# Second layer's 1024x1024 product: tile pairs by Strassen's seven block products with sums carried in PSUM

### What does this kernel compute?

```python
y  = einsum('bct,bcd->bdt', x, W_cond[itok0])            # 64x64 mix of the channels
x1 = x + y @ W_base.T + b_base + 2 * moe_lora(y)         # 8 experts, top 2, rank 16
r   = x1 @ base_weight.T + base_bias                     # 1024 x 1024, the product that is changed
r  += (x1 @ A[itok1].T) @ B[itok1].T                     # LoRA, rank 16, one adapter for each batch
q   = fp8_e4m3(r / s_in)
out = x1 + (q @ fp8_e4m3(w / s_w)) * (s_in * s_w) + bias
```

### What was edited?

Tiles 8 to 63 of layer 1 are taken in pairs. A pair's turned x1 is a 2x2 matrix of blocks (two tiles x two halves of the contracted dimension), the weight one of 2x2 blocks of 512x512. Their product is made of seven block products in place of eight, in the variant of Strassen's scheme whose sums share terms: three operands are halves of the tiles, four are sums of halves (VectorE), and four weight blocks are sums of weight blocks, which POOL makes and splits during layer 0 and stores to HBM; they are loaded into the place of other buffers of layer 1. A block product is 4 blocks of rows x 3 = 12 multiplies of 512 columns. Partial sums go on in PSUM: ScalarE copies one bank to another as the start of a further product, and takes a bank's value at one moment (`snap`) that VectorE later adds to another bank (`mix`). Operands have four slots of high and low parts in place of one pair of tiles. The LoRA A weights are spread by ScalarE in place of POOL from tile 12 on, POOL adds the bias to the residual in two halves and in place, in the output buffer, the rounded value goes straight to its last buffer, and loops over the tiles are written out. The first eight tiles keep the old product.

The core of the diff (new lines; the loads, stores and the last pair are left out):

```diff
+KH = KC // 2
+SUM_TILES = 3 * KH
+PLAIN = 8
+PAIRS = (TILES - PLAIN) // 2
+OPERANDS = 7
+SLOTS = 4
...
+        bank_h = bank_y[:, 2, 0:P]
+        bank_11, bank_21, bank_12, bank_22 = bank_g[:, 0, :], bank_g[:, 1, :], bank_g[:, 2, :], bank_y[:, 3, :]
...
+            def sum_tile(n):
+                return s_even[:, :] if n % OPERANDS in (1, 3) else bank_t[:, :]
+            def slot(n):
+                return (n + 2) % SLOTS
...
+            plain_h = {0: (0, 0), 4: (0, 1), 6: (1, 1)}
+            sums_before = {1: 1, 2: 2, 3: 3, 5: 4}
+            def sums_to(n):
+                return 4 * (n // OPERANDS) + sums_before[n % OPERANDS]
+            def source(n):
+                tile, h = plain_h[n % OPERANDS]
+                return PLAIN + 2 * (n // OPERANDS) + tile, h
+            def slot_free(engine, n):
+                if n in (2, 3):
+                    engine.wait_ge(st_used[n - 2], TILES + PLAIN)
+                elif n >= SLOTS:
+                    engine.wait_ge(product_ps, n - SLOTS + 1)
+            def weights(n):
+                kh, cols = slice(0, KH), slice(0, HALF)
+                i = n % OPERANDS
+                if i in (0, 4, 3):
+                    kh = slice(0, KH) if i == 0 else slice(KH, KC)
+                    cols = slice(HALF, D) if i == 3 else slice(0, HALF)
+                    return w1h_k[:, kh, cols], w1l_k[:, kh, cols]
+                if i == 6:
+                    return w1h_k[:, kh, HALF:D], w1l_k[:, kh, HALF:D]
+                m = {1: 0, 2: 1, 5: 2}[i]
+                return t1h[:, m], t1l[:, m]
...
+                def make_sum(k, i):
+                    if i == 0:
+                        pool.wait_ge(pool_loaded[1], 16 * (raw_before[1] + k + 1))
+                        if k >= 1:
+                            pool.wait_ge(sum_lo, 4 * k)
+                        to, plus, minus = w_sum[:, :], raw[:, 1, :], block(k, 0)
+                    elif i == 1:
+                        pool.wait_ge(sum_lo, 4 * k + 1)
+                        to, plus, minus = w_sum[:, :], block(k, 1), w_sum[:, :]
+                    elif i == 2:
+                        to, plus, minus = raw[:, 1, :], block(k, 1), raw[:, 1, :]
+                    else:
+                        pool.wait_ge(sum_lo, 4 * k + 2)
+                        to, plus, minus = w_sum[:, :], block(k, 2), w_sum[:, :]
+                    pool.tensor_tensor(to, plus, minus, ALU.subtract).then_inc(sum_made, 1)
...
+                def residual(t):
+                    pool.wait_ge(x1_loaded[t % 2], 16 * (t // 2 + 1))
+                    for h in range(2):
+                        half = slice(h * HALF, (h + 1) * HALF)
+                        last = pool.tensor_tensor(obuf[:, t % 2, half], obuf[:, t % 2, half], bias2_sb[:, half], ALU.add)
+                    last.then_inc(x1b_done, 1)
...
+                def high(n):
+                    if n >= OPERANDS * PAIRS:
+                        return
+                    if n % OPERANDS in plain_h:
+                        t, h = source(n)
+                        act.wait_ge(turned_loaded[t % QUAD], 16 * (t // QUAD + 1))
+                        slot_free(act, n)
+                        act.activation(blocked(slots_h[slot(n)]), in_blocks(xq(t), h), ACT.Copy).then_inc(op_hi, 1)
+                    else:
+                        act.wait_ge(sum_done, sums_to(n))
+                        slot_free(act, n)
+                        act.activation(slots_h[slot(n)], sum_tile(n), ACT.Copy).then_inc(op_hi, 1)
...
+                def seed_21(p):
+                    act.wait_ge(product_ps, OPERANDS * p + 1)
+                    act.wait_ge(val_done[0 if p else 1], PLAIN + 2 * p)
+                    act.activation(bank_21, bank_11, ACT.Copy).then_inc(seeded, 1)
+                def seed_22(p):
+                    act.wait_ge(product_ps, OPERANDS * p + 2)
+                    if p >= 1:
+                        act.wait_ge(mixed, 2 * p)
+                    act.activation(bank_22, bank_12, ACT.Copy).then_inc(seeded, 1)
+                def snap(t):
+                    m = t - PLAIN
+                    act.wait_ge(product_ps, OPERANDS * (m // 2) + (6 if m % 2 else 3))
+                    act.wait_ge(rounded_done, t - 1)
+                    act.activation(val[t % 2][:, HALF:D], bank_21, ACT.Copy, scale=inv_in[:, :]).then_inc(snapped, 1)
+                def pair(p):
+                    n, a, b = OPERANDS * p, PLAIN + 2 * p, PLAIN + 2 * p + 1
+                    seed_21(p)
+                    high(n + 4)
+                    seed_22(p)
+                    high(n + 5)
+                    snap(a)
+                    high(n + 6)
+                    high(n + 7)
+                    left(a)
+                    high(n + 8)
+                    if b + QUAD < TILES:
+                        fill_slot(a + QUAD)
+                        fill_slot(b + QUAD)
+                    snap(b)
+                    if p < PAIRS - 1:
+                        high(n + 9)
+                        left(b)
+                        high(n + 10)
...
+                def low(n):
+                    if n >= OPERANDS * PAIRS:
+                        return
+                    hi, lo = slots_h[slot(n)], slots_l[slot(n)]
+                    dve.wait_ge(op_hi, n + 1)
+                    if n % OPERANDS in plain_h:
+                        t, h = source(n)
+                        dve.tensor_tensor(blocked(lo), in_blocks(xq(t), h), blocked(hi), ALU.subtract)\
+                           .then_inc(op_lo, 1)
+                    else:
+                        dve.tensor_tensor(lo, sum_tile(n), hi, ALU.subtract).then_inc(op_lo, 1)
+                def operand_sum(n):
+                    if n >= OPERANDS * PAIRS:
+                        return
+                    p, i = divmod(n, OPERANDS)
+                    a, b = PLAIN + 2 * p, PLAIN + 2 * p + 1
+                    to = blocked(sum_tile(n))
+                    if i == 1:
+                        dve.wait_ge(turned_loaded[b % QUAD], 16 * (b // QUAD + 1))
+                        x, y, op = in_blocks(xq(b), 0), in_blocks(xq(b), 1), ALU.add
+                    elif i == 2:
+                        dve.wait_ge(turned_loaded[a % QUAD], 16 * (a // QUAD + 1))
+                        dve.wait_ge(sum_done, 4 * p + 1)
+                        x, y, op = blocked(sum_tile(n - 1)), in_blocks(xq(a), 0), ALU.subtract
+                    elif i == 3:
+                        dve.wait_ge(op_hi, n)
+                        dve.wait_ge(sum_done, 4 * p + 2)
+                        dve.wait_ge(op_lo, n - 1)
+                        x, y, op = in_blocks(xq(a), 1), blocked(sum_tile(n - 1)), ALU.subtract
+                    else:
+                        x, y, op = in_blocks(xq(a), 0), in_blocks(xq(b), 0), ALU.subtract
+                    if i == 5 or (i != 3 and p >= 1):
+                        dve.wait_ge(op_lo, n - {1: 4, 2: 3, 5: 2}[i])
+                    dve.tensor_tensor(to, x, y, op).then_inc(sum_done, 1)
+                def mix(t):
+                    m = t - PLAIN
+                    bank = bank_22 if m % 2 else bank_12
+                    right = val[t % 2][:, HALF:D]
+                    dve.wait_ge(snapped, m + 1)
+                    dve.wait_ge(lora_ps, 2 * m + (2 if m % 2 else 1))
+                    dve.scalar_tensor_tensor(right, bank, inv_in[:, :], right, ALU.mult, ALU.add).then_inc(mixed, 1)
...
+                def pair(p):
+                    n, a, b = OPERANDS * p, PLAIN + 2 * p, PLAIN + 2 * p + 1
+                    operand_sum(n + 3)
+                    low(n + 2)
+                    if p >= 1:
+                        mix(b - 2)
+                    low(n + 3)
+                    quantize_tile(b - 2)
+                    stack_h(a)
+                    low(n + 4)
+                    operand_sum(n + 5)
+                    low(n + 5)
+                    finish(a - 2, bank_f)
+                    low(n + 6)
+                    low(n + 7)
+                    operand_sum(n + 8)
+                    mix(a)
+                    if p < PAIRS - 1:
+                        quantize_tile(a)
+                        stack_h(b)
+                        operand_sum(n + 9)
+                        low(n + 8)
+                        finish(b - 2, bank_f)
...
+                def product(n, to, fresh, cols=slice(0, HALF)):
+                    pe.wait_ge(op_lo, n + 1)
+                    hi, lo = slots_h[slot(n)], slots_l[slot(n)]
+                    wh, wl = weights(n)
+                    for k in range(KH):
+                        rows = slice(k * P, (k + 1) * P)
+                        pe.matmul(to, hi[:, rows], wh[:, k, cols], start=(fresh and k == 0), stop=False,
+                                  skip_group_check=not fresh)
+                        pe.matmul(to, hi[:, rows], wl[:, k, cols], start=False, stop=False,
+                                  skip_group_check=not fresh)
```

(220 more changed lines are left out.)

493 lines of the change are left out of this document (286 added, 207 removed).

### Where does the old version spend its time?

The page is one execution under the profiler, slowest core; times in us unless marked ns, Lnnn a source line. Parts: engine busy times, 40 slices in busy tenths (PEclk is TensorE's granted clock), DMA queues, the critical chain, the costliest instruction groups (busy, mean ns, idle before and its releaser), DMA issues.

```text
span 1964.6 us, 35995 instructions
## 1 busy us (share of the span) xinstructions
PE 1955.5 (100%) x12527; PEld 1658.5 (84%) x12527; DVE 1372.0 (70%) x3312; ACT 348.5 (18%) x836; POOL 423.9 (22%) x310
## 2 busy tenths in 40 slices
PE   8999999999999999999999999999999999999999
PEld 7999999999999999999977777777777777777776
DVE  7676666687787877866666667666675666766667
ACT  4111111112121221111111111111111111111111
POOL 2345501101111111011122112221122211222111
PEclk9999999999999999999999999999999999999999
DMA  7554433343334333433465555445554445544543
GB/s 231 178 175 130 147 114 98 98 131 117 107 116 119 119 106 113 132 102 99 136 190 156 159 159 158 150 148 155 159 157 150 147 156 158 157 151 146 157 135 94
DMA packets 206891, 275.56 MB, mean 140 GB/s; under 512 B 97638, under 2 KB 153960, under 8 KB 206828
## 3 DMA queue, kind: packets, MB, share of 16 engines
q1 hardware_dynamic: 206252, 274.08, 45.7%
q10 hardware_dynamic: 576, 0.80, 0.1%
HBM read 153.15 MB, written 104.87 MB: 131 GB/s over the span
## 4 chain that ended last, share of the span: by engine, by line
PE 98%; SPq 1%; DMA 0%; DVE 0%; issue 0%; ACT 0%; DVEq 0%
PE bank_g L1136 14%; PE bank_g L1137 13%; PE bank_g L1138 13%; PE bank_g L1210 12%; PE bank_g L1212 12%; PE bank_g L1211 12%; PE bank_y L1235 11%; PE bank_y L1117 3%; PE bank_g L1167 2%; PE bank_g L1168 2%; PE bank_g L1166 2%; PE bank_g L1226 2%; PE bank_g L1262 2%; DMA wq<-b 0%; SPq L368 0%; PE bank_y L1244 0%
## 5 line engine op out<-in xcount | busy, mean ns | idle before, releaser
L1136 PE MATMUL bank_g<-w0h,st_h 128*128 128x384 f32 (+1 forms) x1536 | 521.3, 339 | 1.9 <-DMA wpair<-wc 1.1
L1137 PE MATMUL bank_g<-w0l,st_h 128*128 128x384 f32 (+1 forms) x1536 | 516.1, 336 | 0.0
L1138 PE MATMUL bank_g<-w0h,st_l 128*128 128x384 f32 (+1 forms) x1536 | 515.5, 336 | 0.0
L1210 PE MATMUL bank_g<-w1h,st_h 128*128 128x512 f32 (+1 forms) x1032 | 412.9, 400 | 0.0
L1212 PE MATMUL bank_g<-w1h,st_l 128*128 128x512 f32 (+1 forms) x1032 | 400.9, 388 | 0.0
L1211 PE MATMUL bank_g<-w1l,st_h 128*128 128x512 f32 (+1 forms) x1032 | 399.8, 387 | 0.0
L1136 PEld LDWEIGHTS bank_g<-w0h,st_h 128*128 128x128 f32 x1536 | 288.2, 188 | 17.3 <-issue 15.1
L627 POOL TENSOR_TENSOR ring<-ring,b_base_sb 128x1024 f32<-128x1024 f32 x63 | 150.4, 2403 | 646.1 <-PE bank_y L1117 608.8
L1137 PEld LDWEIGHTS bank_g<-w0l,st_h 128*128 128x128 f32 x1536 | 288.4, 188 | 0.0
L1138 PEld LDWEIGHTS bank_g<-w0h,st_l 128*128 128x128 f32 x1536 | 288.2, 188 | 0.0
L1210 PEld LDWEIGHTS bank_g<-w1h,st_h 128*128 128x128 f32 x1032 | 193.9, 188 | 45.0 <-issue 0.2
(11 more groups left out here) (87 smaller groups left out, 1951.1 us busy)
## 6 DMA issues: line engine op xcount, KB each, us to landing
ring<-x SPq DMA_DIRECT2D x64, 512.0 KB, 4.3
x_scratch<-ring SPq DMA_DIRECT2D x64, 512.0 KB, 2.7
x1t_scratch<-x_blocks SPq DMA_DIRECT2D x256, 128.0 KB, 2.3
ring<-x_scratch SPq DMA_DIRECT2D x64, 512.0 KB, 3.3
out<-obuf SPq DMA_DIRECT2D x63, 512.0 KB, 2.7
b_stack<-b_split SPq DMA_DIRECT2D x384, 64.0 KB, 2.3
ring<-x1t_scratch SPq DMA_DIRECT2D x32, 512.0 KB, 3.3
xq<-x1t_scratch SPq DMA_DIRECT2D x32, 512.0 KB, 3.3
```

The source lines that it names most:

```text
L1136: pe.matmul(to, st_h[:, rows], w0h[:, cols], start=(k == 0), stop=False)
L1137: pe.matmul(to, st_h[:, rows], w0l[:, cols], start=False, stop=False)
L1138: last = pe.matmul(to, st_l[:, rows], w0h[:, cols], start=False, stop=(k == KC - 1))
L1210: pe.matmul(to, st_h[:, rows], w1h_k[:, k, cols], start=(k == 0), stop=False)
```

### What were the times without the change?

| what | us |
|---|---|
| median of three runs (1966.83, 1967.23, 1967.41) | 1967.23 |
| profiled execution, its span | 1964.6 |
| TensorE busy in the span | 1955.5 (100%) |
| VectorE busy | 1372.0 (70%) |
| ScalarE busy | 348.5 (18%) |
| POOL busy | 423.9 (22%) |
| of the 400 us from 1500 to 1900 (layer 1): TensorE, VectorE, ScalarE, POOL busy | 400.00, 268.22, 62.88, 83.11 |

### Faster or slower?

The edit saved 1.6% of the run time.

The changed kernel takes 1935.48 us (median of four runs, 1928.77 to 1939.64) against 1967.32 us before; the ratio is 0.9835, 95% interval 0.982 to 0.9849. That is 31.8 us less. The prediction was 1907 us with a range of 1888 to 1940.

The account below looks back on a forecast made before the run. TensorE sets the second layer's pace, with VectorE becoming a second bound: pairs fall from 30.71 to 28.5 us, giving back 62 us over 28 pairs, less perhaps 2 us for change-over and tail. Predicted 1907 us, range 1888 to 1940.

Parts of the forecast that it names:

- a bound that did not hold: Second layer's pairs: VectorE, wanting about 28.2 us beside TensorE's 28.0, becomes a second bound; 28.5 us a pair taken.
- TensorE's saving, 2.72 us a pair, leaving 27.99 us: Second layer: 96 multiplies of a pair become 84, all on the path, 76 us over 28 pairs.
- VectorE wants 28.2 us a pair and becomes a second bound, so a pair takes 28.5 us: Second layer: VectorE's 26.2 us plus about 2 us under POOL, beside TensorE's 28.0; uneven waits make it 28.5.
- 25.2 us of instructions: VectorE, per second-layer pair: 15.7 us that stay, 8.0 us for low parts and operand sums, about 1.5 us for two mixes.
- 2 us of slowing by POOL: Second layer: POOL's residual add, 2.40 us a tile, slows VectorE by about 2 us in a pair.
- About 1 us a pair in which VectorE waits for ScalarE's high parts: Second layer's pairs: about 1 us of VectorE waiting for ScalarE's high parts, counted within VectorE's 26.2 us.
- The first layer's weight sums run on an engine with room there: First layer: the extra weight sums go to an engine with room; no cost in time was given.
- Change-over and tail may cost 2 us: Change-over and the kernel's tail: a possible extra cost of 2 us.
- The strongest way to a slower kernel, VectorE's chain at 31.5 us a pair: Second layer: VectorE's in-order chain suffers more from POOL and banks; 22 us more, 1989 us; slower kernel given 0.06.

### Why the time fell inside the range but the gain was half of what was forecast

The kernel went from 1967.32 to 1935.48 us, 31.8 us faster; forecast were 1907 us, 60 us faster, in a range of 1888 to 1940. The time lies in the range near its upper end, and in part by luck: the forecast held back 0.5 us a pair of TensorE's saving for a bound that did not hold, and the kernel lost 1.0 us a pair to waits that the forecast did not have.

**The main cause of the measured time.** Seven block products in place of eight take twelve multiplies from a pair of tiles, 12 x 0.2267 = 2.72 us, and 76 us over 28 pairs; less than half of that arrived, because in 12 of the 28 pairs the seventh product waits for a ScalarE copy (the `snap` of the second tile) that stands behind two spreads of LoRA A weights waiting for a late load. With that copy put ahead of the spreads, and nothing else changed, the kernel took 1912.87 us, 22.6 us less, the waits were gone, and a pair fell from 29.0 to 28.07 us.

In the profiled runs 27 pairs took 783.0 us with these waits and 758.0 us without. TensorE's idle time in the waits is 16.6 us of the 25.0. An estimate of the rest: after two of the waits TensorE ran for some 3.4 us at half its clock, which loses 1.7 us each time; and, as TensorE's records overlap, a wait costs more than the idle time that it shows. In the pair that was followed, the seventh product started 1569.88 - 1564.46 = 5.42 us behind the last multiply of the sixth, against 1495.06 - 1491.55 = 3.51 us in a pair without the wait, so 1.91 us were lost where 1.56 us show as idle. Twelve times that 0.35 us are 4.2 us, and 16.6 + 3.4 + 4.2 = 24.2 us.

Step by step:

- *TensorE's saving, 2.72 us a pair, leaving 27.99 us.* Right. In three kernels without the wait (the copy moved, POOL's residual add cut to 8 of 512 columns, and both) a pair takes 28.05 to 28.07 us.
- *VectorE wants 28.2 us a pair and becomes a second bound, so a pair takes 28.5 us.* Wrong, though the pair came out near it, at 29.0 us. VectorE is busy 25.1 us a pair, and with its instructions unchanged and only ScalarE's order changed (24.5 us busy) the pair ran at TensorE's pace. The step was the sum of 25.2 us of instructions, each with the gap behind it, 1 us of waiting, and 2 us of slowing by POOL. With POOL's add cut VectorE is busy 22.9 us, so the instructions were sized too dear by up to 2.3 us, less the short gaps that busy time leaves out; the slowing, 24.5 - 22.9 = 1.6 to 25.1 - 22.9 = 2.2 us, was sized well. It acted in another way than forecast: not as VectorE's load, but by making one load late. With that add cut, and ScalarE's queue in its old order, the kernel took 1907.57 us. That this is the forecast's 1907 us is chance, as that kernel does less work.
- *About 1 us a pair in which VectorE waits for ScalarE's high parts, and no term in which TensorE waits for ScalarE.* This is the step that failed in the forecast's method: the wait that cost most had no place in its sum. The copies between banks and the spreads that moved from POOL to ScalarE are cheap as work (ScalarE is busy 213.36 of 720 us), but their order counts: copy and spread stand in one queue that is worked through in order, and a spread that waits 4.02 us for its load holds up the copy behind it. The copy ran at 1569.16 us, right behind the spread at 1568.74, though its bank was final at about 1564.85. The Trainium skill, in "PSUM — Partial Sum Buffer", section "Engine vs sequencer instructions", calls the queues of ScalarE, VectorE and GpSimd strict FIFO (first in, first out); the trace agrees.
- *The first layer's weight sums run on an engine with room there.* Half wrong. POOL has the room, and under the sums VectorE's casts kept their 2.39 us. But the old weight's splits, moved behind the sums, waited 12.81 us for the sums' stores; at the next casts twelve of them took 7.51 us under five POOL instructions, four of these such splits, and TensorE waited 3.82 us. That the one brought about the other is read from the trace alone. The first layer's part alone, put into the kernel before, took 1972.64 us against 1968.15, 4.5 us more.
- *Change-over and tail may cost 2 us.* Too low. In the tail TensorE waits 5.4 us for VectorE's output add of the third tile from the end, which stands in VectorE's queue behind the rounding of the next tile and a part of the last one, and 1.3 us for the last turned piece. No run took these waits away; with POOL's add cut the first was 3.5 us.
- *The strongest way to a slower kernel, VectorE's chain at 31.5 us a pair.* It did not come; VectorE was busy 25.1 of 29.0 us. But POOL's slowing of VectorE, which this rival named, was the first link of the chain that made TensorE wait.

The account of the profiled run, 1964.6 to 1937.4 us, so -27.2: -76.2 for the multiplies, +10.0 for the later start of the second layer, 27 x (29.0 - 27.99) = +27.3 for the pairs, +6.7 for the two waits of the tail; the sum is -32.2. Of the 5 us that are left, 1.8 us are an fp8 product in the tail that took 5.45 us in place of 3.63, at a granted clock of 0.50 behind the wait of 5.4 us; the others stay unassigned.

### What carries over to other kernels?

When work moves to an idle engine, its busy share says little; follow what stands behind it in that engine's queue, and put the copy that the busiest engine waits for ahead of work that waits for a load. A wait that names one engine (here ScalarE) is to be followed back to its source, here a load that SyncE issued late because VectorE had been slowed by POOL. Here either of two links, taken away alone, gave a pair of 28.05 to 28.07 us, and both together gave no more; so the cheapest link, here a place in a queue, is the one to try first. Work that is only moved to another time needs the same look as new work: the POOL instructions at the first layer's stall were old ones in a new place.

### What did the runs show of the hardware that was not expected?

That two low parts take 3.41 us under POOL's add, in place of 1.38, was known from the kernel before. New is how far this slowing reaches, to small instructions and casts: a subtraction of 0.28 us took 1.26 us, a low part of 0.69 us took 1.66 us under two POOL adds of 2.65 us together, and twelve casts of 2.39 us took 7.51 us under five POOL instructions. They run as if they waited for POOL's instruction to end: the subtraction ended at 1556.04, and POOL's first add at about 1555.87 (1554.54 and half of 2.65). The Trainium skill, in "SBUF — State Buffer", section "Who interferes with whom", describes a port pair that VectorE and GpSimd (POOL) share and that one of them holds for a whole instruction while the other blocks; the trace agrees, and with POOL's add cut to 8 columns VectorE's busy time fell from 25.1 to 22.9 us a pair.

After some of the short waits TensorE's clock fell. In the changed kernel it was granted 1.00 from 1450 to 1452 us, a stretch that ends a wait of 2.1 us, and then 0.66 and 0.50 in the next two stretches of 2 us, that is, down to the 1.2 GHz level; a wait of 1.83 us that ended at 1160.98 was followed by 0.63 and 0.52 in the same way, and after a wait of 1.74 us that ended at 1511.89 us the clock stayed at 1.00. The windows of 2 us (us, then TensorE, weight loads, VectorE, ScalarE and POOL with instruction counts, TensorE's granted clock, DMA share, GB/s):

```profile
1450.00:1452.00 2.00, 0.22 (x1) 0.22 (x2) 1.84 (x7) 1.12 (x4) 0.00 (x0) 1.00 0.87 301
1452.00:1454.00 2.00, 2.00 (x7) 1.59 (x7) 1.97 (x3) 0.56 (x1) 0.69 (x1) 0.66 0.55 141
1454.00:1456.00 2.00, 2.00 (x6) 1.54 (x6) 1.29 (x3) 0.00 (x0) 1.84 (x2) 0.50 0.31 67
1456.00:1458.00 2.00, 2.00 (x48) 1.60 (x50) 0.86 (x2) 1.21 (x2) 0.00 (x0) 0.98 1.10 312
```

So a wait can cost more than its length: the multiplies between 1453 and 1456 us followed each other every 0.43 us in place of 0.23.
